# A graph attention kernel: the mix of neighbours in two halves, and another place for the high half of x

## The edit

On TensorE the mix is split in two pairs of graphs, one behind the second and one behind the fourth first product. On VectorE the second pair's `add_mix` moves from ahead of `low(2)` to behind `low(3)`, and its `statistics1` from ahead of `low(4)` to behind it. On ScalarE `x_high` moves from behind the second gelu to behind the fifth.

```diff
@@ scalar, step
-                        if scores and c == 1:
+                        if scores and c == 4:
                             x_high(t + 3)
@@ vector, step
                 if mix:
                     add_mix(t + 2, 0)
-                    add_mix(t + 2, 1)
                 low(2)
                 if mix:
                     statistics1(t + 2, 0)
                 if close:
                     aggregate2(t - 1)
                 low(3)
                 if mix:
-                    statistics1(t + 2, 1)
+                    add_mix(t + 2, 1)
                 if before_last:
                     statistics3(t - 2, part=0)
                 low(4)
                 if mix:
+                    statistics1(t + 2, 1)
                     aggregate1(t + 2)
@@ tensor
-            def mix_neighbours(u):
+            def mix_neighbours(u, pairs=range(2)):
                 pe.wait_ge(pt_done, u + 1)
                 pe.wait_ge(x_lo_done, u + 1)
...
                 for b in range(G):
+                    if b // 2 not in pairs:
+                        continue
@@ tensor, step
                     for c in range(KF):
                         first_product(t, c, first_of)
-                        if mix and c == 1:
-                            mix_neighbours(t + 2)
+                        if mix and c in (1, 3):
+                            mix_neighbours(t + 2, pairs=(c // 2,))
```

## What the kernel has to compute

```python
for l in range(3):
    si = x @ attn_w[l, :d]
    sj = x @ attn_w[l, d:]
    scores = si[:, :, None] + sj[:, None, :] + attn_b[l]
    scores = jnp.where(scores >= 0, scores, 0.2 * scores)
    scores = jnp.where(mask, scores, -jnp.inf)
    attn = jax.nn.softmax(scores, axis=-1)
    agg = jnp.einsum('bij,bjd->bid', attn, x)          # the mix
    h = layernorm(x + agg, g1[l], beta1[l])
    ff = jax.nn.gelu(h @ W1[l] + b1[l], approximate=False) @ W2[l] + b2[l]
    x = layernorm(h + ff, g2[l], beta2[l])
y = _layernorm(x0 + x)
```

## Where the time went without the edit

| | before |
|---|---|
| time, median of three | 1221.78 us |
| time of the profiled execution | 1223.68 us |
| its span | 1221.7 us |
| TensorE busy | 1184.9 us (97%) |
| VectorE busy | 1056.9 us (87%) |
| ScalarE busy | 1073.7 us (88%) |
| GpSimd busy | 797.9 us (65%) |
| granted TensorE clock, mean | 0.993 |

### One profiled run, no edit

One profiled execution on the slowest core, in us unless ns is written; L12 is line 12 of the kernel. 1 busy time (PEld: TensorE's weight loads), 2 busy tenths in 40 slices (PEclk: granted clock), 3 DMA queues, 4 the chain that ended last, 5 costly groups with the idle time before them and its releaser, 6 DMA issues.

```text
span 1221.7 us, 27394 instructions
## 1 busy us (share of the span) xinstructions
PE 1184.9 (97%) x7697; PEld 1077.9 (88%) x7697; DVE 1056.9 (87%) x2989; ACT 1073.7 (88%) x1917; POOL 797.9 (65%) x646
## 2 busy tenths in 40 slices
PE   2999999999999999999999999999999999999997
PEld 2788999999999988999999999998999888888996
DVE  7998898888888888888888888888899999999747
ACT  4889999999999989999999999998999988998863
POOL 3787777766654346545654554354588887888896
PEclk9999999999999999999999999999999999999999
DMA  6664522332221444222322221243332433333421
GB/s 211 199 209 130 179 98 89 95 111 78 78 70 53 139 129 144 92 86 88 90 83 87 70 70 53 70 149 117 100 105 86 121 99 108 104 106 107 134 87 52
DMA packets 120464, 130.72 MB, mean 107 GB/s; under 512 B 13992, under 2 KB 98636, under 8 KB 120396
## 3 DMA queue, kind: packets, MB, share of 16 engines
q1 hardware_dynamic: 118652, 127.55, 32.9%
q10 hardware_dynamic: 1744, 2.36, 0.6%
HBM read 83.51 MB, written 46.37 MB: 106 GB/s over the span
## 4 chain that ended last, share of the span: by engine, by line
PE 72%; DMA 7%; DVE 6%; issue 5%; POOL 5%; SPq 2%; ACT 2%; POOLq 0%; DVEq 0%; ACTq 0%
PE ps_hid L1528 22%; PE ps_mlp L1581 11%; PE ps_mlp L1576 11%; PE ps_mlp L1577 11%; PE ps_hid L1532 11%; PE ps_mix L1460 4%; DMA blocked<-masks 4%; DMA sj_parts<-sj_blocks 3%; POOL w_raw L680 2%; SPq L450 1%; PE ps_scores L1482 1%; DVE dot_junk L986 1%; DVE neg_scores L1047 1%; POOL scratch L638 1%; DVE stats L1104 1%
## 5 line engine op out<-in xcount | busy, mean ns | idle before, releaser
L1576 PE MATMUL ps_mlp<-w_hi,act_hi 128*128 128x256 f32 x1528 | 378.2, 285 | 0.5 <-ACT act_hi L888 0.5
L1577 PE MATMUL ps_mlp<-w_lo,act_hi 128*128 128x256 f32 x1528 | 374.7, 283 | 0.0
L1171 DVE TENSOR_TENSOR act_lo<-ps_hid,act_hi 128x512 fp32r<-128x512 f32 x384 | 261.7, 682 | 107.6 <-ACT act_hi L888 106.5
L885 ACT ACTIVATE ps_hid<-ps_hid,cols 128x512 f32<-128x512 f32 x384 | 253.8, 661 | 53.5 <-PE ps_hid L1532 37.5
L1576 PEld LDWEIGHTS ps_mlp<-w_hi,act_hi 128*128 128x128 f32 x1528 | 292.6, 191 | 2.6 <-ACT act_hi L888 0.7
L1577 PEld LDWEIGHTS ps_mlp<-w_lo,act_hi 128*128 128x128 f32 x1528 | 293.0, 192 | 1.9
L351 POOL TENSOR_TENSOR X<-X,g_rows 128x1024 f32 (+1 forms) x46 | 113.6, 2470 | 216.6 <-ACT X L831 216.6
L1528 PE MATMUL ps_hid<-ht_hi,w_hi 128*128 128x512 f32 x764 | 239.9, 395 | 4.0 <-DVE act_lo L1171 3.9
L888 ACT ACTIVATE act_hi<-ps_hid 128x512 fp32r<-128x512 f32 x384 | 229.9, 599 | 12.1
L1532 PE MATMUL ps_hid<-ht_lo,w_hi 128*128 128x512 f32 x764 | 236.4, 390 | 0.9 <-DVE ht_lo L1163 0.9
L1528 PE MATMUL ps_hid<-ht_hi,w_lo 128*128 128x512 f32 x764 | 236.2, 390 | 0.0
(11 more groups left out here) (114 smaller groups left out, 1910.2 us busy)
## 6 DMA issues: line engine op xcount, KB each, us to landing
zt_raw<-z_parts SPq DMA_DIRECT2D x188, 128.0 KB, 2.8
z_parts<-res SPq DMA_DIRECT2D x46, 512.0 KB, 2.6
sj_rows<-sj_parts SPq DMA_DIRECT2D x46, 256.0 KB, 5.3
blocked<-masks SPq DMA_DIRECT2D x32, 256.0 KB, 5.6
w_raw<-in_x_dram SPq DMA_DIRECT2D x16, 512.0 KB, 6.0
out_dram<-w_raw SPq DMA_DIRECT2D x15, 512.0 KB, 3.2
w_raw<-in_L_gnn_W_dram SPq DMA_DIRECT2D x4, 1024.0 KB, 8.4
X<-in_x_dram SPq DMA_DIRECT2D x4, 1024.0 KB, 7.3
```

What stands on the lines that cost most here:

```text
L885: act.activation(ps_hid[c % 3][:, :], ps_hid[c % 3][:, :], ACT.Gelu, bias=col(b1_cols, u, c)).then_inc(gelu_done, 1)
L1171: dve.tensor_tensor(act_lo[:, c, :], ps_hid[c % 3][:, :], act_hi[:, c, :].bitcast(F32), ALU.subtract).then_inc(act_lo_done, 1)
L1576: pe.matmul(dst, act_hi[:, c, tok], w2_hi[:, c, :], start=(c == 0), stop=False)
L1577: pe.matmul(dst, act_hi[:, c, tok], w2_lo[:, c, :], start=False, stop=False)
```

## On the chip

Run time went up by 0.89%.

The changed kernel takes 1232.44 us (median of four runs, 1232.26 to 1234.04) against 1221.59 us (median of four, 1221.19 to 1222.72): a ratio of 1.0089, 95% interval 1.0077 to 1.0102, so 10.85 us slower. The profiled execution has a span of 1230.5 us, 8.8 us over that of before; it understates the difference, because the profiled execution of before, 1223.68 us, was slower than each of the four timed ones. Lines 1528, 1532 and 1576 of the kernel before are lines 1530, 1534 and 1578 of the changed one. TensorE's granted clock is 0.994 against 0.993.

A forecast was written before the change was run, and what follows sets the result against it. TensorE was taken as the bound where the change acts; 33 us of new waits in 44 steps less 12 us of removed waits gave 21 us more, 1243 us, with a range of 1226 to 1256 us.

The forecast's parts named there:

- TensorE is the bound, and no work is added: In the stretch where the change acts, TensorE runs products, mix and transposes back to back; only the order changes.
- ScalarE has no hole behind the fifth gelu, and the delay meets TensorE at the eighth chunk of the first graph's second product: On ScalarE, of the 1.06 us of `x_high` some 0.85 are left at the eighth pair, against 0.06 us slack.
- The wait is 0.75 us a step, 33 us in 44 steps: TensorE stands still about 0.75 us per unit at the eighth chunk; the 44 steps with scores make 33 us.
- The waits for low halves shrink by 12 of 18.0 us: In TensorE's first products, about 12 of 18.0 us waiting for VectorE's low halves go, nearly all in the last layer.
- ScalarE's later steps move with TensorE and cost nothing further: On ScalarE, later steps start later together with TensorE; this adds nothing to the forecast time.
- The other side: ScalarE makes up the delay before the eighth chunk, leaving 12 us gain: 1210 us; faster by over 0.2%: chance 0.12.

## Afterwards

### Why the prediction was right in its direction, and what it mis-sized

The prediction was 1243 us, 21 us slower, with a range of 1226 to 1256; measured were 1232.44 us, 10.85 us slower. The main cause is the place of `x_high`, ScalarE's pass over 1024 columns that makes the high half of x. With nothing else changed, moving it from behind the second gelu to behind the fifth took the kernel from 1222.08 to 1233.31 us; with it one gelu earlier than in the change, behind the fourth, the changed kernel took 1220.61 us.

- **TensorE is the bound, and no work is added.** Right: its 7697 multiplies are the same in both traces, and a middle step grew from 24.31 us (the whole of it TensorE's) to 24.69 us by a wait of TensorE.
- **ScalarE has no hole behind the fifth gelu, and the delay meets TensorE at the eighth chunk of the first graph's second product.** Right in place and kind. Before, the eighth high half was finished 0.06 us before TensorE loaded it. Now TensorE waits for it once in each step: 45 waits of its weight loads, 15.2 us, and the stretch of high halves took 2.29 in place of 1.91 us.
- **The wait is 0.75 us a step, 33 us in 44 steps.** This is the term that was mis-sized: it measured 0.38 us a step, 16.8 us in all. It rested on gelu pairs catching up only 0.07 us each, from 0.66 + 0.60 us of work and a gap of 0.03 us. The gap is there, between a gelu and the rounding that waits for its result. But the operation behind the rounding, if its input lies ready, starts about 0.10 us before the rounding ends, and that was left out: `x_hi` starts at 617.51, when the rounding runs from 617.01 to 617.61. So a pair whose product lies ready takes 1.17 to 1.19 us (gelus at 618.46, 619.63 and 620.82), against TensorE's 1.36, and catches up 0.17 to 0.19. By the same overlap `x_high` put the sixth gelu back by 618.46 - 616.32 - 1.36 = 0.78 us, where the figures of the forecast give 1.06 less 0.07, 0.99 us. Two pairs later 620.82 - 616.32 - 3 x 1.36 = 0.42 us are left, and the slack of 0.06 us makes 0.36, near the 0.38 measured. Put one pair later still, behind the sixth gelu, `x_high` cost 0.18 us a step more, and the kernel took 1240.23 us. (The forecast's 0.85 less 0.06 is 0.79 and not 0.75; that slip is small beside the miss.)
- **The waits for low halves shrink by 12 of 18.0 us.** Right by that listing, in which 5.5 us are left, but the listing counts stops twice: 14.1 us are waits of weight loads and 3.9 us waits of multiplies, eight of these nine at the same stops. The loads wait 10.1 us less, and some of a load's wait is time in which multiplies still run. As time it is less again: the first products and the mix became 7.3 us shorter, the rest of the steps 0.9 us. Of the 7.3 us, 5.9 lie in the last layer, where nearly all was expected. So cost and gain were both put too high, by some 16 and 4 us, and the second miss hid a part of the first.
- **ScalarE's later steps move with TensorE and cost nothing further.** In the changed kernel this held: outside the wait named above no stretch of the steps grew in sum. How far it holds elsewhere is open. With VectorE's new order alone, the kernel took 1219.71 us, 2.4 us less than before; ScalarE's wait for the norm's factors, whose measurement that order delays, rose from 21.3 to 57.8 us. In the first two layers nearly every step still took 24.31 us, so there that wait cost nothing; what it took in the last layer was not isolated.

The other side, 1210 us if ScalarE made up the delay ahead of the eighth chunk, was not reached even without the delay: with `x_high` behind the fourth gelu nothing is late at that chunk, and the time was 1220.61 us. The way to a small gain was one line away, behind the product whose hole is there. Nor was the split of the mix needed for it: with VectorE's order alone, the mix whole and `x_high` in its old place, the kernel took 1219.71 us.

### What to carry to other kernels

An operation without urgency on a side engine belongs where that engine waits for the bound engine anyway. When work on the bound engine is moved, the holes on the side engines move with it, each to the operation behind the moved work, and a filler has to be put exactly there: one gelu further cost 11.8 us here. How fast a queue catches up has to be read from a stretch in which its input lies ready, not from one in which it is paced by another engine.

### What the runs showed of the hardware

In these traces ScalarE's records overlap when the next operation finds its input ready, and have a gap when it needs the result of the one before. In the changed kernel a gelu whose product lay ready started at 619.63, with the rounding ahead of it recorded until 619.14 + 0.60 = 619.74, an overlap of 0.11 us; the rounding that needs the gelu's result started at 620.32, 0.03 us after its end at 620.29. The Trainium skill, on the page "ScalarE: Activation LUTs", section "What ACT_TABLE_LOAD costs", states that back-to-back activations overlap by about 93 ns. The 0.10 to 0.11 us of this trace agree. So the sum of recorded durations is too long for such a row of operations by about a tenth of a microsecond for each link that isn't a dependence. Here leaving that out doubled a forecast cost: the link from a rounding to the next gelu and the links on both sides of `x_high` were priced at nothing, where they are overlaps of about 0.10 us. Four such links lie ahead of the eighth gelu, some 0.4 us in all, and the forecast wait was 0.37 us too long.
